# Stacking copies, squares, padded values, late features, the first gate and the first LayerNorm moved to other steps

**Trace summary.** How to read it: one execution, slowest core, us unless ns; L and a number is a source line. 1 busy time by engine, 2 the same in 40 slices (tenths; PEclk the granted TensorE clock), 3 DMA queues, 4 the chain that set the end, 5 groups by cost and what they waited for, 6 DMA issues and landing times.

```text
span 300.6 us, 8112 instructions
## 1 busy us (share of the span) xinstructions
PE 276.3 (92%) x2916; PEld 158.2 (53%) x2916; DVE 244.6 (81%) x611; ACT 184.0 (61%) x298; POOL 180.8 (60%) x344
## 2 busy tenths in 40 slices
PE   8699999978978978999999999989799999999995
PEld 7255445434544535556566565655555455555444
DVE  2768999997998999989999898989966786776443
ACT  4276778766866667778888788776557312333330
POOL 5812875998899456977878877852635444322400
PEclk9899999999999999999999999999989999999999
DMA  7990000241142002445353535440000011011112
GB/s 209 305 187 15 3 1 2 77 110 35 36 124 55 0 4 68 118 115 135 98 147 87 146 95 139 128 123 5 7 7 2 0 36 35 2 35 36 35 38 70
DMA packets 26232, 21.57 MB, mean 72 GB/s; under 512 B 4400, under 2 KB 25552, under 8 KB 25936
## 3 DMA queue, kind: packets, MB, share of 16 engines
q1 hardware_dynamic: 25616, 20.11, 25.4%
q10 hardware_dynamic: 576, 0.94, 1.0%
HBM read 4.26 MB, written 2.10 MB: 21 GB/s over the span
## 4 chain that ended last, share of the span: by engine, by line
PE 51%; POOL 16%; issue 10%; DVE 8%; DMA 6%; SPq 5%; ACT 4%; ACTq 0%; POOLq 0%; DVEq 0%
PE psum L280 45%; POOL xn_tile L1175 4%; DMA q_st<-m_T 3%; SPq L307 3%; POOL rstd L1172 2%; DVE mx L954 2%; ACT probs L786 1%; DVE hid L898 1%; POOL sq L1158 1%; SPq L303 1%; DMA w_early<-early 1%; DMA x_tok<-x 1%; POOL rstd L1097 1%; PE psum L492 1%; PE psum L458 1%
## 5 line engine op out<-in xcount | busy, mean ns | idle before, releaser
L954 DVE TENSOR_REDUCE mx<-psum 128x8 f32<-128x1024 f32 x64 | 76.2, 1210 | 8.0 <-PE psum L280 7.0
L786 ACT ACTIVATE probs<-psum 128x1024 f32<-128x1024 f32 x64 | 64.7, 1022 | 9.7 <-PE psum L280 5.9
L280 PE MATMUL psum<-w_early,h0T 128*128 128x512 f32 x128 | 69.5, 629 | 0.0
L819 ACT ACTIVATE g_act<-psum,w_late 128x512 f32<-128x512 f32 x32 | 22.0, 687 | 42.9 <-PE psum L280 42.7
L280 PE MATMUL psum<-probs,v_pad 128*32 128x128 f32 x1024 | 41.7, 281 | 1.2 <-ACT probs L786 1.1
L280 PE MATMUL psum<-h2T,w_late 128*128 128x512 f32 x64 | 30.1, 596 | 0.0
L280 PEld LDWEIGHTS psum<-probs,v_pad 128*32 128x32 f32 x1024 | 24.3, 110 | 10.8 <-ACT probs L786 3.5
L280 PE MATMUL psum<-g_act,w_late 128*128 128x512 f32 (+1 forms) x72 | 28.8, 545 | 0.0
L898 DVE SCALAR_TENSOR_TENSOR hid<-psum,rstd,gate 128x512 f32<-128x512 f32 x32 | 24.8, 775 | 4.4 <-PE psum L280 1.8
L763 ACT ACTIVATE hrnd<-hid,qscale 128x512 f32<-128x512 f32 x32 | 23.1, 722 | 8.6 <-DVE qscale L922 8.1
L280 PE MATMUL psum<-q_st,k_st 64*128 64x128 bf16 x512 | 25.4, 219 | 2.7 <-DMA q_st<-m_T 2.2
(11 more groups left out here) (129 smaller groups left out, 551.8 us busy)
## 6 DMA issues: line engine op xcount, KB each, us to landing
q_st<-q_part SPq DMA_DIRECT2D x48, 128.0 KB
k_st<-k_part SPq DMA_DIRECT2D x48, 128.0 KB, 2.4
x_tok<-x SPq DMA_DIRECT2D x8, 256.0 KB, 8.3
out<-out_t SPq DMA_DIRECT2D x7, 256.0 KB, 2.2
w_late<-late SPq DMA_DIRECT2D x1, 1159.5 KB, 7.9
w_early<-early ACTq DMA_DIRECT2D x3, 256.0 KB, 4.4
k_st<-k_st SPq DMA_DIRECT2D x4, 128.0 KB, 5.7
q_st<-q_st SPq DMA_DIRECT2D x4, 128.0 KB
```

Of the source, the lines that this page charges most:

```text
L280: return nc.tensor.matmul(o, w, m, start=start, stop=stop, skip_group_check=shares)
L786: nc.scalar.activation(probs[:, n % 3, :, :, :].rearrange("p f j q -> p (f j q)"), psum[:, pair[0]:pair[1] + 1, :].rearrange("p a b -> p ( ...
L819: nc.scalar.activation(g_act[:, f, :], bank(F1_BANKS[(FC * g + f) % 3]), ACT.Gelu_apprx_tanh, bias=wl("b_f1")[:, f:f + 1]).then_inc(c_gelu ...
L954: v.tensor_reduce(mx[:, c % 2, :, r, :], psum[:, pair[0]:pair[1] + 1, :].rearrange("p f (j k) -> p f j k", j=4), X_AXIS, ALU.max, negate=T ...
```

**Starting point.**

- time, median of 3 runs: 301.0 us (297.82 to 301.8)
- profiled execution, its time and span: 302.36 us, span 300.6 us
- TensorE, VectorE, ScalarE, GpSimd busy: 92%, 81%, 61%, 60% of the span
- TensorE busy in 60 to 100, 120 to 160, 160 to 200, 200 to 230 us: 34.56, 38.41, 38.38, 26.60 us
- granted clock in the same windows: 1.00, 1.00, 1.00, 0.94
- TensorE's waits for xn_tile from GpSimd: 5.4 us in 4
- TensorE's wait for w_abs from VectorE: 2.4 us, once
- TensorE's waits for the copied maxima (DMA into q_st): 2.2 us in 4

**Computes.**

```python
# block 0
scale = cond @ norm_w.T + 1.0
h = x * (scale[:, None, :] * rsqrt(mean(x * x, -1) + 1e-6))
val, gate = split(h @ up_w.T, 2)              # 512 each
h = val * gelu(gate)
x = act_quant(h) @ weight_quant(down_w).T + x # int8-like rows, ternary weights
# block 1
t = silu(t_embd @ W_t1.T + b_t1) @ W_t2.T + b_t2
g1, b1, g2, b2, a1, a2 = split(silu(t + c_embd) @ W_c.T + b_c, 6)
h = layernorm(x) * g1 + b1
q, k, v = heads(h @ W_qkv.T + b_qkv)
o = softmax(q @ k.T / sqrt(8)) @ v
x = x + (o @ W_o.T + b_o) * a1
h = layernorm(x) * g2 + b2
x = x + (gelu_tanh(h @ W_f1.T + b_f1) @ W_f2.T + b_f2) * a2
```

**Change tried.** SyncE's stacking copies stand in other steps, and k's row 2 goes one step later; one group more of the sums of squares goes to VectorE, and GpSimd's squares, with two buffers, to other steps; half of v_pad's zeros and its ones go to VectorE; late features follow the second exponentials; the first output projection runs in halves, two steps earlier, and ScalarE applies its gate; the first LayerNorm's steps are spread.

```diff
+SUMS_DIRECT = 3
+SQUARE_AT = {2: 3, 4: 4, 8: 5, 10: 6, 18: 7}
+SUM_AT = {3: 3, 9: 4, 13: 5, 15: 6, 21: 7}
+RMS_AT = {3: 2, 5: 3, 10: 4, 18: 5, 20: 6, 26: 7}
...
-FRONT = {25: ("proj", 0), 27: ("res", 0), 30: ("norm", 0), 31: ("proj", 2)}
+HALF = GRP // 2
+FRONT = {23: ("half", 0), 24: ("half", 1), 25: ("res", 0), 30: ("norm", 0), 31: ("proj", 2)}
...
-                if stage == 3 and b >= 0 and g < NG:
-                    third_k(g)
+                if b >= 0 and stage == 0:
+                    if g < NG:
+                        last_of_first_q(g)
+                    if 2 < g <= NG:
+                        third_k(g - 1)
+                if b >= 0 and g < NG:
+                    if stage == 1:
+                        sp.wait_ge(q_step, 3 * g + 2)
+                        stack_q(g, [3, 4])
+                        sp.wait_ge(k_cast, g + 1)
+                        stack_k(g, [0, 3])
+                    if stage == 2:
+                        stack_k(g, [5])
+                        third_q(g)
+                        sp.wait_ge(k_step, 3 * g + 2)
+                        stack_k(g, [1])
+                    if stage == 3:
+                        stack_k(g, [4])
                 if stage == 3 and g + 1 < NG:
                     first_q(g + 1)
-                if b >= 0 and g < NG:
-                    if stage == 0:
-                        last_of_first_q(g)
-                    if stage == 1:
-                        second_q_first_k(g)
-                    if stage == 2:
-                        third_q(g)
-                        second_k(g)
...
+            def project_half(h):
+                pe.wait_ge(b_norm, GRP // 2)
+                t = slice(h * HALF * P, (h + 1) * HALF * P)
+                mm(bank(MISC_BANK)[:, t], wl("wo"), feat[:, t]).then_inc((half_mm, c_proj_mm)[h], 1)
...
-                if b in LATE_LN_AT:
-                    features(LATE_LN_AT[b])
                 if 0 <= b - 1 < B:
                     weigh(b - 1, 1)
                 if pre:
                     max_scores(b + LEAD, 0)
                 if on:
                     exp_scores(b, 1)
+                if b in LATE_LN_AT:
+                    features(LATE_LN_AT[b])
...
+            def gate_half(h):
+                act.wait_ge((half_mm, c_proj_mm)[h], 1)
...
+                for s in range(h * HALF, (h + 1) * HALF):
+                    last = nc.scalar.activation(projT[:, s, :], bank(MISC_BANK)[:, s * P:(s + 1) * P], ACT.Identity,
+                                                bias=gate_bias[:, s:s + 1], scale=mods[:, 4, s:s + 1])
+                last.then_inc((half_gated, c_proj)[h], 1)
...
+            v.memset(v_pad[:, 0, :, :, :].rearrange("p s j c -> p (s j c)"), 0.0).then_inc(v_zero_set, 1)
...
+                if s == 1:
+                    sums_of_squares(2)
+                    mean_squares(2)
+                if s in SUM_AT:
...
                 if b == 25:
-                    gate_projection(0)
-                if b == 27:
                     add_residual(0, MISC_BANK)
...
-                if b == 27:
+                if b == 26:
                     statistics(0)
...
+            p.memset(v_pad[:, 1, :, :, :].rearrange("p s j c -> p (s j c)"), 0.0).then_inc(v_zero_set, 1)
             pool.wait_ge(const_set, 6)
             rms(0)
-            for n in range(2):
-                p.memset(v_pad[:, n, :, :, :].rearrange("p s j c -> p (s j c)"), 0.0).then_inc(v_zero_set, 1)
...
+                if b == 27:
+                    center(0)
                 if b == 28:
-                    layer_norm(0)
+                    scale_centered(0)
```

More of the change, by code:

```diff
@@ L131 @@
 SHARED_FILLS, FILLS, OWNER = numbered()
-SHARED = {f: n for n, f in enumerate(f for f in SHARED_FILLS if f[0] not in ("proj", "res", "norm"))}
+SHARED = {f: n for n, f in enumerate(f for f in SHARED_FILLS if f[0] not in ("half", "proj", "res", "norm"))}
 FILL_AT = {f: n for n, f in enumerate(FILLS)}
@@ L180, in build @@
         b_ov = sb("b_ov", [D, 1])
+        gate_bias = sb("gate_bias", [D, GRP])
         zero_b = sb("zero_b", [HROWS, GT], BF16)
@@ L195, in build @@
         w_ternT = sb("w_ternT", [P, FC, D], BF16)
-        sq = sb("sq", [P, GT])
+        sq = sb("sq", [P, 2, GT])
         ssq = sb("ssq", [P, B])
@@ L264, in build @@
         shared_mm, shared_set = sem("shared_mm"), sem("shared_set")
+        half_mm, half_gated, gate_bias_set = sem("half_mm"), sem("half_gated"), sem("gate_bias_set")
         q_cast, k_cast, q_step, k_step = sem("q_cast"), sem("k_cast"), sem("q_step"), sem("k_step")
@@ L445, in taken_out @@
                 kind, n = fill
-                if kind in ("proj", "res", "norm"):
+                if fill == ("half", 0):
+                    pe.wait_ge(half_gated, 1)
+                elif fill == ("half", 1):
+                    pe.wait_ge(c_proj, 1)
+                elif kind in ("proj", "res", "norm"):
                     pe.wait_ge({"proj": c_proj, "res": c_x2, "norm": c_h2T}[kind], n + 1)
@@ L496, in front @@
                 shared_free(kind, g)
-                if kind == "proj":
+                if kind == "half":
+                    project_half(g)
+                elif kind == "proj":
                     output_projection(g, MISC_BANK)
@@ L788, in exps @@
                                      scale=DH ** -0.5).then_inc(b_exp, 1)
+            def gate_half(h):
+                act.wait_ge((half_mm, c_proj_mm)[h], 1)
+                if h == 0:
+                    act.wait_ge(gate_bias_set, 1)
+                for s in range(h * HALF, (h + 1) * HALF):
+                    last = nc.scalar.activation(projT[:, s, :], bank(MISC_BANK)[:, s * P:(s + 1) * P], ACT.Identity,
+                                                bias=gate_bias[:, s:s + 1], scale=mods[:, 4, s:s + 1])
+                last.then_inc((half_gated, c_proj)[h], 1)
             def attention(b):
                 on, c = 0 <= b < B, b + LEAD - 1
-                if b in LATE_LN_AT:
-                    save_features(LATE_LN_AT[b])
                 if on:
@@ L797, in attention @@
                     exps(b, 1)
+                if b in LATE_LN_AT:
+                    save_features(LATE_LN_AT[b])
                 if late_proj(b):
                     save_projection(*late_proj(b))
+                if FRONT.get(b, ("", 0))[0] == "half":
+                    gate_half(FRONT[b][1])
                 if 0 <= c < B:
@@ L837, in sums_of_squares @@
                 for b in range(GRP * g, GRP * (g + 1)):
-                    v.tensor_tensor_reduce(sq[:, b % GRP * D:(b % GRP + 1) * D], tile_cols(x_tok, b), tile_cols(x_tok, b), 1.0, 0.0,
+                    v.tensor_tensor_reduce(sq[:, 0, b % GRP * D:(b % GRP + 1) * D], tile_cols(x_tok, b), tile_cols(x_tok, b), 1.0, 0.0,
                                            ALU.mult, ALU.add, ssq[:, b:b + 1]).then_inc(ssq_set, 1)
@@ L850, in _ @@
             mean_squares(1)
+            dve.wait_ge(v_zero_set, 2)
+            for at in ONES_AT:
+                v.memset(v_pad[:, :, :, :, :].rearrange("p n s j (h c) -> p (n s j) h c", h=2)[:, :, :, at:at + 1], 1.0).then_inc(v_const_set, 1)
             dve.wait_ge(down_loaded, 16)
@@ L924, in gated_mlp @@
                     quantize_down()
[L925 to L929, removed]
+                if s == 1:
+                    sums_of_squares(2)
+                    mean_squares(2)
+                if s in SUM_AT:
+                    g = SUM_AT[s]
+                    dve.wait_ge(sq_set, g + 1 - SUMS_DIRECT)
+                    v.tensor_reduce(ssq[:, g * GRP:(g + 1) * GRP], sq[:, g % 2, :].rearrange("p (s d) -> p s d", s=GRP), X_AXIS, ALU.add).then_inc(ssq_set, 1)
+                    dve.wait_ge(ssq_set, SUMS_DIRECT * GRP + g + 1 - SUMS_DIRECT)
                     mean_squares(g)
@@ L1029, in attention @@
                     late_normalized(LATE_LN_AT[b + 3])
-                if b == 27:
+                if b == 20:
+                    v.tensor_scalar(gate_bias[:, :], mods[:, 4, 0:GRP], b_ov[:, :], None, ALU.mult).then_inc(gate_bias_set, 1)
+                if b == 26:
                     statistics(0)
@@ L1142, in _ @@
             p.memset(q_st[0][:, :, :].rearrange("p h t -> p (h t)").bitcast(F32), 0.0).then_inc(stack_const_set, 1)
+            p.memset(v_pad[:, 1, :, :, :].rearrange("p s j c -> p (s j c)"), 0.0).then_inc(v_zero_set, 1)
             pool.wait_ge(const_set, 6)
             rms(0)
-            for n in range(2):
-                p.memset(v_pad[:, n, :, :, :].rearrange("p s j c -> p (s j c)"), 0.0).then_inc(v_zero_set, 1)
-            pool.wait_ge(v_zero_set, 2)
-            for at in ONES_AT:
-                p.memset(v_pad[:, :, :, :, :].rearrange("p n s j (h c) -> p (n s j) h c", h=2)[:, :, :, at:at + 1], 1.0).then_inc(v_const_set, 1)
             rms(1)
             def gated_mlp(s):
-                if s % GRP == 0 and 2 <= s // GRP + 1 < NG:
-                    g = s // GRP + 1
+                if s in SQUARE_AT:
+                    g = SQUARE_AT[s]
```

(15 more changed lines are left out.)

**After the run.** New time over old: 1.0821, so slower.

The changed kernel takes 324.25 us (median of 4 runs, 323.23 to 324.81), the kernel before 299.41 us beside it (297.55 to 301.8): ratio 1.0821, 95% interval 1.0721 to 1.0921, slower by 8%. The kernel before spreads: its executions of 302 us and more have a granted clock of 0.987 or less, the ratios leave those out, and the profiled one (302.36 us) is one of them.

What follows compares the result with a forecast made beforehand. The prediction took TensorE to set the pace from 120 to 200 us, busy 38.4 of each 40 us. Base 301 + 16 for waits + 6 for the clock - 9 of gains = 314 us, range 305 to 323.

Steps and rivals of the forecast that it cites:

- The late copy would land after TensorE reached the scores, once in each of six groups: Attention, groups 2 to 7: k's row 2, issued at about 147.1, lands at 149.5; first maximum scores had started at 146.82.
- Six waits of 2.7 us, 16 us: At the first maximum scores of groups 2 to 7, TensorE waits about 2.7 us each for k's row 2, some 16 us.
- The lower clock behind a wait, put at 1 us each, 6 us: After TensorE's waits in attention the clock falls at least sometimes; estimated at 1 us on each, 6 us.
- Gains of 9 us elsewhere: Savings outside the late copy, from w_abs, xn_tile, 205 to 218 us and fewer issues, together some 9 us.
- most of a 2.4 us wait for w_abs: VectorE no longer stands still behind GpSimd's fill of v_pad, so most of the 2.4 us wait goes.
- 2 of 5.4 us waited for xn_tile: One square less and earlier root steps on GpSimd may take 2 of the 5.4 us waited.
- 2 to 3 us near 205 to 218 us: With the gate on ScalarE and spread norm steps, waits from 205 to 218 us shrink by 2 to 3 us.
- The fourth part, up to 2 us from fewer issues ahead of the maxima's copy: In SyncE's queue, fewer issues ahead of the copy of the maxima save up to 2 us.

**Why the prediction was wrong in size, and right in side and cause.**

**The cause.** The changed kernel took 324.25 us against 299.41 us because SyncE issues the last copy that a group's first maximum scores need, k's row 2, one step later than before, behind the copy of the maxima and one of q. With this copy alone put back in its old step the changed kernel took 297.83 us, so it costs 26.4 us: 18.3 us are the stall itself and 8.1 us the lower clock behind it (316.15 us when the waits were filled with products that are thrown away, which kept the clock up). With this copy alone moved, the old kernel took 325.62 us.

**The late copy would land after TensorE reached the scores, once in each of six groups: right.** The prediction read this from the old trace: a landing some 2.4 us after an issue placed behind two others. In the changed kernel 2.5 us pass from the issue to the scores (146.47 to 148.98), and TensorE waits six times. VectorE waits for the same landing, 16.6 us in five casts of k, as the prediction said. The page "DMA: Bandwidth & Descriptors" of the Trainium skill, in "Anatomy of one DMA — SWDGE (gpsimd) path", puts a fixed cost of about 2.0 us on a DMA issued through GpSimd, mostly the wait until the write is confirmed. The copies here are issued by SyncE, another path; their 2.4 us to landing, for 128 KB, is near a cost of that size.

**Six waits of 2.7 us, 16 us: too small, 19.1 us measured (2.48 to 3.96 us each).** The prediction held TensorE's arrival at the scores fixed. But the same change takes a batch's late features out from ahead of those scores: in the old trace the scores came 0.92 us after the issue of the maxima's copy (145.90 to 146.82), in the changed one they are due after 0.58 us (145.24 to about 145.82), 0.34 us sooner against the same queue. Where the copy alone was moved and the features stayed ahead, the waits came to 16.5 us, 2.75 us each, the forecast size. The longest wait, 3.96 us, has a second part: two copies of q before it were issued over 2.48 instead of 1.18 us, and SyncE came to the maxima's copy late.

**The lower clock behind a wait, put at 1 us each, 6 us: right in kind, rather too small.** With nothing but products of ones put into the waits the clock stayed at its upper level, the kernel took 316.15 instead of 324.25 us, and a group 17.7 instead of 19.2 us. That is 8.1 us by medians, 6.4 us by the ratios to the kernel before.

**Gains of 9 us elsewhere: the term that failed most.** With only k's copy put back, the rest of the change gave a ratio of 0.994 (0.9883 to 0.9997) to the kernel before, about 1.8 us. Three of the four parts of this forecast (most of a 2.4 us wait for w_abs, 2 of 5.4 us waited for xn_tile, 2 to 3 us near 205 to 218 us) show in the traces at about these sizes. VectorE's step that takes the mean squares, which had lasted 2.49 us while GpSimd filled v_pad, took 0.17 us in the changed kernel, TensorE's wait for w_abs fell from 2.4 us to 0.7 us, its waits for xn_tile from 5.4 to 3.8 us, and v's first projection came at 99.7 instead of 103.8 us. With k's copy put back, TensorE's idle time from 200 to 230 us fell from 3.4 to 1.35 us. The Trainium skill's page "SBUF — State Buffer", "SBUF: two separate sides", says that VectorE, in some of its operations, and GpSimd share a pair of ports under an exclusive lock, held for a whole instruction. The 2.49 us step, which ended as GpSimd's fill did (12.33 and 12.30 us), agrees; whether the step is one of these operations is not shown.

The fourth part, up to 2 us from fewer issues ahead of the maxima's copy, does not show. With k's copy put back, the four groups from batch 4's to batch 20's projection of k took 3.1 us more than before (59.96 against 56.86 us): three took 14.1 to 14.6 us, against 14.2 before, and one 17.2 us, where a copy of k landed 3.9 us after its issue, TensorE waited 1.54 us and the clock fell behind it. That is one trace; how often such a landing comes, and whether the new order of the issues has a part in it, is not shown. And the trace of this build ends 5.3 us before the old one (295.3 against 300.6 us), while by the ratio it is only 1.8 us ahead: the old kernel's profiled execution was itself a long one, 302.36 us, with a granted clock of 0.92 in its first 15 us and 0.77 from 218 to 224 us. Gains counted against that execution are therefore larger than gains against the median.

**The sum.** 299.4 + 19.1 for the waits + 6.4 to 8.1 for the clock - 1.8 for the rest gives 323 to 325 us, the measured time. The forecast of 314 us (range up to 323 us) had the loss in the right place, with its gains about 7 us too large, its waits 3 us and its clock 0.4 to 2.1 us too small, and its base of 301 us 1.6 us too high; the measured time lies 1.25 us above the range.

**What to carry to other kernels.**

In a queue that issues in order behind a wait, find for each transfer its last reader and count from the issue to the landing before moving it: a balanced number of issues a step doesn't help if the one with the nearest deadline goes to the back. When such a transfer stalls an engine, price the wait and then the work behind it at the lower clock; here six waits of 19.1 us in all became a loss of 26.4 us. Look also at what else the change moves between two points whose distance the forecast uses, and don't add up gains read from one execution that was longer than the median.

**What the runs showed of the hardware.**

The clock's fall outlasts the wait: behind a wait of 3.16 us TensorE's granted clock was low for about 7 us (the window from 149 to 156 us has 0.53), and a wait of 1.54 us, in the build with k's copy put back, with one of 0.39 us after it, was followed by products of 1.08 instead of 0.64 us too. Where the six waits were filled with products of ones, waits of 0.26 to 1.35 us, each behind 2.27 us of these products, left the clock at 1.00. These are the upper and the lower of its two levels, 2.4 and 1.2 GHz. Products that compute nothing were worth 6.4 to 8.1 us here, though the kernel gains far more when the wait itself goes (26.4 us).
